# Narrow attention layers: weighted sum in fp32 with the values stationary, four heads side by side, instead of split halves with the probabilities stationary

**Trace summary.** One profiled execution on the slowest core, in us unless ns is written; L12 is line 12 of the kernel. 1 busy time (PEld: TensorE's weight loads), 2 busy tenths in 40 slices (PEclk: granted clock), 3 DMA queues, 4 the chain that ended last, 5 costly groups with the idle time before them and its releaser, 6 DMA issues.

```text
span 3003.7 us, 46653 instructions
## 1 busy us (share of the span) xinstructions
PE 2169.7 (72%) x16433; PEld 1366.3 (45%) x16433; DVE 1897.4 (63%) x4245; ACT 915.5 (30%) x1281; POOL 1002.6 (33%) x786
## 2 busy tenths in 40 slices
PE   3677776877587687687687379277877787777876
PEld 2243443434254354354345367154545555454554
DVE  3775758594867867867865442275764747575662
ACT  0332324241333333333334022032322323232331
POOL 2342435152334334334334032233322323342431
PEclk7576676867798898898899589657668587887887
DMA  6104040601000000000000233514135060404220
GB/s 151 29 26 40 1 64 1 109 1 65 22 1 1 9 1 1 9 1 1 8 1 10 78 122 103 94 42 63 30 33 71 3 109 2 64 14 51 36 29 28
DMA packets 74060, 114.60 MB, mean 38 GB/s; under 512 B 5356, under 2 KB 67180, under 8 KB 69752
## 3 DMA queue, kind: packets, MB, share of 16 engines
q1 hardware_dynamic: 70776, 107.56, 19.0%
q0 software_dynamic: 3072, 4.20, 0.7%
HBM read 86.54 MB, written 25.19 MB: 37 GB/s over the span
## 4 chain that ended last, share of the span: by engine, by line
PE 31%; issue 25%; DVE 22%; DMA 8%; POOL 7%; ACT 4%; SPq 3%; DVEq 0%; POOLq 0%; ACTq 0%
DMA KS<-parts 7%; PE PS L1535 4%; POOL PL L949 4%; PE PS L1625 3%; DVE NEG L857 3%; SPq L593 3%; DVE m_NEG L1454 2%; PE PS L1015 2%; PE PS L1947 2%; PE PS L1958 2%; DVE m_QS L1432 2%; POOL QKP L656 2%; PE PS L980 2%; PE PS L1589 2%; PE PS L1043 2%
## 5 line engine op out<-in xcount | busy, mean ns | idle before, releaser
L949 POOL TENSOR_TENSOR PL<-PT 128x512 f16<-128x512 f32 (+2 forms) x320 | 416.7, 1308 | 865.8 <-ACT PT L741 848.8
L857 DVE TENSOR_REDUCE NEG<-PS 128x1 f32<-128x512 f32 (+4 forms) x640 | 369.0, 605 | 206.1 <-PE PS L1015 143.4
L1015 PE MATMUL PS<-KS,QS 96*128 96x512 bf16 (+3 forms) x768 | 315.2, 455 | 238.1 <-DMA KS<-parts 109.6
L741 ACT ACTIVATE PT<-PS 128x1024 f32<-128x1024 f32 (+1 forms) x320 | 285.3, 895 | 405.6 <-PE PS L1043 271.3
L1043 PE MATMUL PS<-QS,KS 98*128 98x512 bf16 (+3 forms) x768 | 272.8, 457 | 57.1 <-ACT QS L732 56.3
L1275 POOL TENSOR_TENSOR m_PL<-m_PT 128x512 f16<-128x512 f32 x192 | 207.5, 1091 | 140.5 <-ACT m_PT L1341 136.1
L1015 PEld LDWEIGHTS PS<-KS,QS 96*128 96x128 bf16 x768 | 81.4, 115 | 347.1 <-DVE NEG L857 169.6
L1589 PE MATMUL PS<-m_KS,m_QS 128*128 128x512 f16 x256 | 122.4, 491 | 160.2 <-DVE m_NEG L1454 129.3
L732 ACT COPY QS<-PS 2x1024 bf16<-2x1024 bf16 x96 | 96.4, 1004 | 414.3 <-PE PS L1029 412.9
L911 DVE TENSOR_TENSOR TMP<-PS,G 128x512 f32<-128x512 f32 x48 | 33.2, 692 | 298.3 <-PE PS L1132 239.9
L1341 ACT ACTIVATE m_PT<-PS 128x512 f32<-128x512 f32 x256 | 150.3, 597 | 224.2 <-PE PS L1610 222.5
(11 more groups left out here) (228 smaller groups left out, 4345.7 us busy)
## 6 DMA issues: line engine op xcount, KB each, us to landing
parts<-QKP SPq DMA_DIRECT2D x36, 512.0 KB, 2.9
QS<-parts SPq DMA_DIRECT2D x72, 256.0 KB, 12.6
KS<-parts SPq DMA_DIRECT2D x72, 256.0 KB, 17.2
e_W<-in_w_fc1e SPq DMA_DIRECT2D x8, 1024.0 KB, 4.8
e_W<-in_w_fc2e SPq DMA_DIRECT2D x8, 1024.0 KB, 6.9
w_fc<-in_fc SPq DMA_DIRECT2D x6, 1024.0 KB, 13.4
w_ada<-in_ada SPq DMA_DIRECT2D x3, 1536.0 KB, 7.8
G<-gates SPq DMA_DIRECT2D x3, 1024.0 KB, 4.7
```

Source lines behind the costliest of these rows:

```text
L741: act.activation(n.PT[:, h % PB, b0:b0 + wd], PS[:, bank:bank + 2, :].rearrange("p a b -> p (a b)")[:, 0:wd], ACT.Exp, scale=L.scale).then ...
L857: dve.tensor_reduce(n.NEG[:, j, t0:t0 + nt], PS[:, k % 2, 0:nt * keys].rearrange("p (a b) -> p a b", b=keys), AX.X, ALU.max, negate=True). ...
L949: eng.tensor_tensor(n.PL[:, h % PB, c0:c1], n.PT[:, h % PB, c0:c1], high(n.PT, h)[:, c0:c1], ALU.subtract)\
L1015: mm = pe.matmul(PS[:, k % 2, col:col + nk], n.QS[0:KROWS, h, t * P:(t + 1) * P], n.KS[0:KROWS, h, k0:k0 + nk], start=True, stop=not L.causal)
```

**Old kernel.**

| | before |
|---|---|
| time, median of 3 runs | 2998.51 us (2998.01 to 2999.78) |
| the profiled execution, first to last instruction | 3003.7 us |
| TensorE busy (matmul / weight load) | 2169.7 us, 72% / 1366.3 us, 45% |
| VectorE busy | 1897.4 us, 63% |
| GpSimd busy | 1002.6 us, 33% |
| ScalarE busy | 915.5 us, 30% |
| mean granted TensorE clock | 0.777 of full speed |
| chain that ended last | TensorE 31%, issue 25%, VectorE 22%, DMA 8%, GpSimd 7%, ScalarE 4% |

**Reference program.**

```python
h = layer_norm(x) * (1 + scale) + shift
q, k, v = split(h @ w_qkv)                       # 16 heads of 16
attn = softmax(q @ k.T * hd ** -0.5)             # layer 2: in windows; layer 3: causal
o = attn @ v                                     # the part that the change touches
x = x + gate * (o @ w_proj + b_proj)
h2 = layer_norm(x) * (1 + scale2) + shift2
x = x + gate2 * (gelu(h2 @ w_fc1 + b1) @ w_fc2 + b2)
```

**Modification.** The low parts of the probabilities and of the values go, with the 16-bit views. The weighted sum is an fp32 matmul the other way round: the values of one head, padded from 17 to 32 columns, are the stationary operand, and PT streams, up to 512 queries at once. Four heads write four groups of 32 partitions of one PSUM bank. When four heads are complete, ScalarE copies the bank to SBUF (OU), TensorE turns it back with four fp32 transposes into the same bank, and VectorE divides from there. The ring of PT has six heads instead of three. HT shares its memory with OT, OU with TMP, and the weights of the wide layer are loaded after the last weighted sum of layer 0 instead of after its last values.

```diff
+VCOL = 32
+NPB = 6
+QUADS = HEADS // 4
...
-            n.HT = sb("HT", [P, C2, T], within=s)
             n.QKF = sb("QKF", [P, 2 * C2, T], within=s)
             n.QKP = sb("QKP", [P, 3, 2 * C2, T], BF16, within=s)
-            n.VF = sb("VF", [P, TT, HEADS, VW], within=s)
+            n.VF = sb("VF", [P, TT, HEADS, VCOL], within=s)
             n.XB = sb("XB", [P, TT, D], within=s)
             n.TMP = sb("TMP", [P, TT, D], within=s)
             n.QS = sb("QS", [KMAX, HEADS, T], BF16, within=s)
             n.KS = sb("KS", [KMAX, HEADS, T], BF16, within=s)
-            n.VP = sb("VP", [P, TT, HEADS, 2, VW], F16, within=s)
             n.NEG = sb("NEG", [P, 2, TT], within=s)
             n.NEGP = sb("NEGP", [P, 2, TT, 2], BF16, within=s)
-            n.PT = sb("PT", [P, PB, TT * T], within=s)
-            n.PL = sb("PL", [P, PB, TT * T], F16, within=s)
-            n.OLO = sb("OLO", [P, 2, TT, VW], within=s)
-            n.OSUM = sb("OSUM", [P, 2, TT, VW], within=s)
-            n.RS = sb("RS", [P, 2, TT], within=s)
+            n.PT = sb("PT", [P, NPB, TT * T], within=s)
+            n.OU = n.TMP[:, 0:2, :].rearrange("p a d -> p (a d)")
+            n.RS = sb("RS", [P, TT, 4], within=s)
             n.ON = sb("ON", [P, TT, D], within=s)
             n.OT = sb("OT", [P, C2, T], within=s)
-            n.XN2, n.HT2 = n.ON, n.OT
+            n.XN2 = n.ON
+            n.HT = n.HT2 = n.OT
...
-        sp.wait_ge(L.s_v_ready, L.past["v_ready"] + B * TT)
+        sp.wait_ge(L.s_pv_done, L.past["pv_done"] + B * HEADS)
         load_wide_weights(sp, g, g.L[1])
...
+        pool.memset(n.VF[:, :, :, VW:VCOL], 0.0)
...
-            low_parts(pool, g, L, i, h, L.low_pool, L.s_lo_pool)
...
+        def output_rows(u):
+            act.wait_ge(L.s_pv_done, L.past["pv_done"] + i * HEADS + 4 * u + 4)
+            if u > 0:
+                act.wait_ge(L.s_o_turned, L.past["o_turned"] + i * QUADS + u)
+            act.copy(n.OU[:, :], PS[:, 6, :]).then_inc(L.s_o_rows, 1)
...
-                if h >= PB:
-                    act.wait_ge(L.s_pv_done, L.past["pv_done"] + i * HEADS + h - PB + 1)
+                if h >= NPB:
...
+            if p % 2 == 0 and p >= 2:
+                output_rows(p // 2 - 1)
+        output_rows(QUADS - 1)
...
-        link(dve.tensor_tensor(
+        dve.tensor_tensor(
             n.VF[:, t, :, 0:HD], PS[:, 6 + t // 2, t % 2 * D:(t % 2 + 1) * D].rearrange("p (h d) -> p h d", d=HD),
-            L.rows[:, ROW_BV, :].rearrange("p (h d) -> p h d", d=HD), ALU.add), wait=t == TT - 1)
+            L.rows[:, ROW_BV, :].rearrange("p (h d) -> p h d", d=HD), ALU.add).then_inc(L.s_v_ready, 1)
     for c in range(2 * C2):
         dve.wait_ge(L.s_qk_r1, L.past["qk_r1"] + b * 4 + c + 1)
         dve.tensor_copy(n.QKP[:, 1, c, :], n.QKF[:, c, :]).then_inc(L.s_qk_mid, 1)
-    for t in range(TT):
-        link(dve.tensor_copy(n.VP[:, t, :, 0, :], n.VF[:, t, :, :]), wait=t == TT - 1)
-    for t in range(TT):
-        dve.tensor_tensor(n.VP[:, t, :, 1, :], n.VF[:, t, :, :], n.VP[:, t, :, 0, :],
-                          ALU.subtract).then_inc(L.s_v_ready, 1)
...
-        def outputs(p):
-            dve.wait_ge(L.s_pv_done, L.past["pv_done"] + i * HEADS + 2 * p + 2)
-            ov = PS[:, 6, 0:2 * TT * 2 * VW].rearrange("p (a s d) -> p a s d", s=2, d=VW)
-            olo, osum = (x[:, :, :, :].rearrange("p h t d -> p (h t) d") for x in (n.OLO, n.OSUM))
-            link(dve.tensor_copy(olo, ov[:, :, 1, :]))
-            dve.tensor_tensor(osum, ov[:, :, 0, :], olo, ALU.add).then_inc(L.s_o_free, 1)
-            dve.wait_ge(L.s_o_free, L.past["o_free"] + 1 + i * PAIRS + p + 1)
-            link(dve.reciprocal(n.RS[:, :, :], n.OSUM[:, :, :, HD]))
-            for j in (0, 1):
-                h = 2 * p + j
-                dve.tensor_tensor(n.ON[:, :, HD * h:HD * (h + 1)], n.OSUM[:, j, :, 0:HD],
-                                  n.RS[:, j, :].unsqueeze(2).to_broadcast([P, TT, HD]), ALU.mult).then_inc(L.s_on, 1)
+        def outputs(u):
+            dve.wait_ge(L.s_o_turned, L.past["o_turned"] + i * QUADS + u + 1)
+            ov = PS[:, 6, :].rearrange("p (t e d) -> p t e d", e=4, d=VCOL)
+            link(dve.reciprocal(n.RS[:, :, :], ov[:, :, :, HD]))
+            dve.tensor_tensor(n.ON[:, :, 4 * HD * u:4 * HD * (u + 1)].rearrange("p t (e d) -> p t e d", d=HD),
+                              ov[:, :, :, 0:HD], n.RS[:, :, :].unsqueeze(3).to_broadcast([P, TT, 4, HD]), ALU.mult)\
+                .then_inc(L.s_o_free, 1)
...
-            low_parts(dve, g, L, i, h, L.low_dve, L.s_lo_dve)
             if h + LEAD < HEADS:
                 maxima(h + LEAD, range(split, NA))
-            if h % 2 == 1 and h > LAG:
-                outputs((h - LAG) // 2)
+            if h % 4 == 2 and h >= 6:
+                outputs(h // 4 - 1)
             if 4 <= h < 9 and not last:
                 norm_in(dve, g, L, link, i + 1, [h - 4])
             elif 4 <= h < 9 and L.next:
                 norm_in(dve, g, L.next, link, 0, [h - 4])
-        outputs(PAIRS - 1)
+        outputs(QUADS - 1)
...
-        def weigh(h, t):
-            if t == 0 and h == 0 and last and L.next:
+        def weigh(u, k):
+            if u == 0 and k == 0 and last and L.next:
                 pe.wait_ge(L.next.s_ms, L.next.past["ms"] + 1)
-            if t == 0 and h % 2 == 0:
-                pe.wait_ge(L.s_o_free, L.past["o_free"] + i * PAIRS + h // 2 + 1)
-            if t == 0:
-                head = i * HEADS + h + 1
-                pe.wait_ge(L.s_lo_dve, L.past["lo_dve"] + head * len(L.low_dve))
-                pe.wait_ge(L.s_lo_pool, L.past["lo_pool"] + head * len(L.low_pool))
-            c0 = ((h % 2) * TT + t) * 2 * VW
-            ks = L.keys_of[t]
-            for k in ks:
-                a = L.at[k, t]
-                for part, weights in enumerate((high(n.PT, h), n.PL[:, h % PB, :])):
-                    mm = pe.matmul(PS[:, 6, c0:c0 + 2 * VW], weights[:, a:a + P],
-                                   n.VP[:, k, h, :, :].rearrange("p s d -> p (s d)"),
-                                   start=k == ks[0] and part == 0, stop=k == ks[-1] and part == 1)
-            if t == TT - 1:
-                mm.then_inc(L.s_pv_done, 1)
+            if k == 0:
+                pe.wait_ge(L.s_b_free, L.past["b_free"] + (i * HEADS + 4 * u + 4) * NS)
+                pe.wait_ge(L.s_o_free, L.past["o_free"] + i * QUADS + u + 1)
+            q0, nq, a = L.span[k]
+            for e in range(4):
+                h = 4 * u + e
+                mm = pe.matmul(PS[VCOL * e:VCOL * (e + 1), 6, q0:q0 + nq], n.VF[:, k, h, :],
+                               n.PT[:, h % NPB, a:a + nq], start=k == 0, stop=k == TT - 1)
+                if k == TT - 1:
+                    mm.then_inc(L.s_pv_done, 1)
+        def turn_rows(u):
+            pe.wait_ge(L.s_o_rows, L.past["o_rows"] + i * QUADS + u + 1)
+            for t in range(TT):
+                mm = pe.transpose(PS[:, 6, t * P:(t + 1) * P], n.OU[:, t * P:(t + 1) * P], g.ident[:, :])
+            mm.then_inc(L.s_o_turned, 1)
         pe.wait_ge(L.s_qk_ready, L.past["qk_ready"] + i * 192 + 192)
         pe.wait_ge(L.s_v_ready, L.past["v_ready"] + i * TT + TT)
                 if h + LEAD < HEADS:
                     first_scores(h + LEAD, range(q * NA // TT, (q + 1) * NA // TT))
                 second_scores(h, [s for s in range(NS) if s * TT // NS == q])
-                if h >= LAG and q > 0:
-                    weigh(h - LAG, q - 1)
                 if q == 1 and h % 2 == 1 and h + 1 < HEADS:
                     turn_maxima(h // 2 + 1)
-            if h >= LAG:
-                weigh(h - LAG, TT - 1)
-        for h in range(HEADS - LAG, HEADS):
-            for t in range(TT):
-                weigh(h, t)
-        pe.wait_ge(L.s_on, L.past["on"] + i * HEADS + HEADS)
+                if h >= 4 and h % 4 == 0 and q >= 2:
+                    weigh(h // 4 - 1, q - 2)
+                if h >= 4 and h % 4 == 1 and q < 2:
+                    weigh(h // 4 - 1, q + 2)
+                if h >= 4 and h % 4 == 2 and q == 1:
+                    turn_rows(h // 4 - 1)
+        for k in range(TT):
+            weigh(QUADS - 1, k)
+        turn_rows(QUADS - 1)
+        pe.wait_ge(L.s_o_free, L.past["o_free"] + 1 + i * QUADS + QUADS)
```

More of the change, by code:

```diff
@@ L58, in config @@
     c = Space()
-    c.name, c.causal, c.eps, c.gelu, c.scale, c.dve_links = name, causal, eps, gelu, HD ** -0.5, 78
+    c.name, c.causal, c.eps, c.gelu, c.scale, c.dve_links = name, causal, eps, gelu, HD ** -0.5, 58
     wt = window // P
@@ L80, in config, with narrow_totals @@
                 c.at[k, t] = c.b_base[s] + col + P * t - q0
[L82 to L88, removed]
+    c.span = {k: (q0, n, c.b_base[s] + col) for s, slot in enumerate(c.b_slots) for k, col, q0, n in slot}
+    c.total = narrow_totals(len(c.a_slots), len(c.b_slots))
     return c
-def narrow_totals(na, ns, n_low_dve, n_low_pool):
+def narrow_totals(na, ns):
     per_batch = dict(
```

(29 more changed lines are left out.)

**Outcome.** Run time went down by 4.2%.

| | before | after |
|---|---|---|
| time, median of 4 runs | 2999.15 us (2998.01 to 3000.78) | 2874.19 us (2868.99 to 2881.26) |
| the profiled execution | 3003.7 us | 2867.2 us |
| TensorE matmul / weight load busy | 2169.7 / 1366.3 us | 2099.1 / 1209.8 us |
| VectorE busy | 1897.4 us | 1502.4 us |
| GpSimd busy | 1002.6 us | 586.6 us |

The ratio is 0.958, with a 95% interval of 0.9562 to 0.9598: 125 us less.

What follows compares the result with a forecast made beforehand. VectorE (88 us) and TensorE (79 us) were taken to bound narrow attention together, 110 us per layer-0 batch. From 2998 us, attention saves 144 and joints 48, the tail costs 48: 2854, say 2850 us, range 2715 to 2985.

Steps and rivals of the forecast that it cites:

- VectorE sheds some 30 of 88 us in a batch of layer 0: VectorE, layer 0 batch: 12.1 us of low parts, most of 11.3 us of divisions, about 9 of 11.0 us of casts go.
- The guess that GpSimd's activity was what lengthened the cast: Attention, VectorE: the eight-element cast takes 1569 ns because GpSimd works at the same time; about 9 of its 11.0 us go.
- fp32 streaming: Weighted sum on TensorE, layer 0 batch: 128 records, 55 us serial, 14 side by side; at worst some 25 us above 14.
- The way to the other side: Four heads' fp32 matmuls run serially, clock near 0.64; layer-0 batch gains 60 us TensorE work against 15 removed; 3120 us; slower 0.17.
- The old short matmuls: Old weighted sum, layer 0 batch: 512 short matmuls of 193 ns, heavily overlapped, about 15 us, replaced by the fp32 streaming.
- 12 us saved in each of the 12 batches' attention: Attention of the 12 narrow batches: about 12 us saved in each, 144 us in all.
- longer tail: End of each narrow batch's attention: last four heads, copy, turn and division cost 4 us each, 48 us in all.
- the joints: Joints of the narrow batches: no longer making VP saves about 4 us each, 48 us in all.

**Why the prediction was right.**

The prediction was 2850 us, faster; measured were 2874 us. Here are the kernels that were timed, against about 3000 us for the one before, and what their traces show for the narrow layers: attention in layers 0, 2 and 3, and the stretch from there to the last MLP matmul, in us, each summed over its batches.

| kernel | time | layer 0 | layer 2 | layer 3 | MLP, all |
|---|---|---|---|---|---|
| before | 2999 | 415.9 | 263.8 | 300.4 | 627.9 |
| changed | 2874 | 365.9 | 217.7 | 300.6 | 597.7 |
| changed, GpSimd busy as before | 2973 | 427.8 | 247.7 | 301.1 | 594.9 |
| changed, one head after another | 3165 | 504.5 | 291.6 | 387.6 | 587.8 |
| changed, one bf16 pass, without the low halves | 2843 | 340.5 | 223.6 | 274.2 | 619.8 |
| before, GpSimd's subtractions out | 2849 | 326.2 | 221.3 | 278.8 | 624.2 |
| before, all subtractions out, all matmuls kept | 2777 | 300.1 | 207.6 | 251.8 | 613.3 |
| before, no low parts of the probabilities at all | 2774 | 300.8 | 202.6 | 251.1 | 626.9 |

**The main cause.** The kernel got faster because the subtractions that made the low halves went, GpSimd's first of all. Taking GpSimd's alone out of the old kernel gave 2849 us, 154 us less; putting nearly the same amount of GpSimd work into the new kernel (387 us of 417), with no other engine waiting for it, brought it back to 2973 us, 99 of its 125 us. GpSimd made VectorE's small instructions on SBUF wait until its own had ended (a cast of 128x8 elements: 1569 ns before, 174 ns after), and those stand between the score maxima and the second scores, head pair after head pair. With that work put in, TensorE was also granted a lower clock, 0.64 instead of 0.81 in the same batch, and that made up more of the loss in layer 0 (40 of 62 us) than its idle time did. How the other 55 us of the 154 come about isn't separated: in the old kernel the weighted sum also waited for GpSimd's halves. Layer 3 is where this shows, for there that work cost nothing in the new kernel, but taking GpSimd's subtractions out of the old one gave 22 us.

**"VectorE sheds some 30 of 88 us in a batch of layer 0."** Right, and too low by a fifth: 90.3 to 51.8 us, 39 us. The guess that GpSimd's activity was what lengthened the cast was right and is shown.

**"fp32 streaming: 14 us if the four heads run side by side, 55 if not."** Right about the mechanism, and near at both ends. They run side by side (32 records of 512 columns in 3.64 us, against 8 in 3.62 us when they share a column group), and TensorE is busy with them for 18.6 to 20.6 us in a batch of layer 0. Forced one after another the busy time is 55.4 us and the kernel takes 3165 us. The way to the other side was priced at 3120 us, with the clock near 0.64; it was 0.82 to 0.89 in layer 0, so the price came near with one of its conditions wrong. The old short matmuls, put at about 15 us, were 22 us of busy time at their clock of 0.56 to 0.64, so the new sum keeps TensorE busy no longer than the old one did, though at a higher clock.

**"12 us saved in each of the 12 batches' attention, less 4 us each for a longer tail", 96 us in all.** The total came out at 95.9 us in the two traces, by luck. How 30 us less on VectorE become 12 us of time was not worked out, and the distribution was wrong: where 8 us a batch were expected, layer 0 gave 12.5, layer 2 11.5 and layer 3 none. Layer 0's rows were carried over to layers that were not read. In layer 3 the cast took 286 ns before, where it took 1449 in layer 0, and putting GpSimd's work into the new kernel lengthened nothing there. Taking all low parts of the probabilities out gave layer 3 about 12 us a batch (300.4 to 251.1 us over four), and the new form took exactly that back (300.6).

**The saving and the price were both too small, and offset each other.** Predicted were 144 us saved in attention and 48 lost again by the tail. The runs show 227 us for the low parts of the probabilities alone, and 100 us for the new form, in which what the joints gave is already counted. This is the term that was mis-sized, and that the total came near is luck. By the traces the new form costs 130 us in attention against the old form without low parts (884 against 755 us) and gets 29 back in the MLP stretches and 9 elsewhere. Of the 130, 40 are the longer ends of the batches: 3.4 us each, near the 4 predicted. But that is against a kernel whose ends the removal had shortened; against the kernel before, the ends grew by 0.9 us a batch. The price left out lies in grouping by four heads, with the copy and the turning back: even with a single bf16 pass the new form stays 69 us above the old one without low parts (2843 against 2774 us). In attention that is 84 us, of which 21 are the ends and 63 lie within the batches, and 16 come back outside attention. What in the grouping makes up the 63 wasn't tried and stays open, and so does the part of the ring of six heads.

**"4 us at each joint, 48 us, from no longer making VP" (the values' high and low parts).** The size nearly held (30 us in the MLP stretches, 10 outside both kinds of stretch), the cause in part didn't. With one bf16 pass VP isn't made either, yet the twelve MLP stretches take 619.8 us, against 627.9 before and 597.7 in the changed kernel: at most 8 of the 30 us are VP. The rest goes with the clock, which was 0.92 to 0.93 in ten of the twelve MLP stretches of before and 0.97 to 1.00 in nine of the twelve after. Streaming two fp32 records instead of one bf16 record is worth 22 us in these stretches (597.7 against 619.8). But nothing peculiar to fp32 is needed: the old form with all its 16-bit matmuls and no subtractions, which still makes VP, had 0.95 to 0.97 in the first three batches of layer 0 and took 613.3 us. The 10 us outside come with the new form, VP among it: the four kernels with it took 1385 to 1389 us there, the four without it 1394 to 1401. The later load of the wide layer's weights belongs to it too and wasn't tried alone.

**Why TensorE's matmuls were not the point.** Half of the old weighted sum's matmuls, 2176 of them and 180 us of busy time, cost 3 us when put back (2777 against 2774 us). They overlap, and with them the granted clock was higher: attention took 5 us more and the MLP stretches 13.5 us less.

**What to carry to other kernels.**

Before work is put on GpSimd to relieve VectorE, look in the timeline for small VectorE instructions on SBUF that end together with a GpSimd instruction: their mean in the lines view (1569 ns for eight elements) gives it away. Where they stand in a dependent chain, GpSimd work that nothing waits for can still cost time: 387 us of it cost 99 us here, nearly all in layers 0 and 2. When a change both removes something and puts a new form in its place, time the removal alone as well: here 2774 us with the old form show that the new one gives 100 us away, which "faster by 4%" would have hidden, though that kernel leaves the low halves out of the sum and so computes something coarser. Read every kind of stage before multiplying one stage's saving by their number.

**What the runs showed of the hardware.**

- Four fp32 matmuls with 32 stationary columns each, in four groups of 32 output partitions, run fully side by side when the four follow one another key block by key block: 32 records of 128x512 in 3.64 us, against 8 in 3.62 us when one head's key blocks come all in a row and share a column group. That order alone made 2874 or 3165 us.
- VectorE's SBUF-to-SBUF casts, adds and multiplies of a few elements wait for a running GpSimd instruction to end (1.64 us and 1.79 us instead of 0.15 to 0.17; in the kernel before, all 87 casts and subtractions of 128x8 that began at least 0.25 us before the end of a GpSimd instruction ended 25 to 32 ns after it), while its 640 maxima, read from PSUM, took 605 ns on average before, 608 after, and 608 with GpSimd loaded again. The Trainium skill, "SBUF — State Buffer", section Who interferes with whom, calls the port pair that the two engines share an exclusive lock and says that reductions on this chip never contend; both agree with these rows, though the rows don't tell whether the maxima were spared as reductions or because they read PSUM.
- Adding matmul work can pay some of itself back: two fp32 records instead of one bf16 record raised the granted clock in the batches read from 0.69 to 0.81 (layer 0) and from 0.62 to 0.79 (layer 2), not in layer 3 (0.79 and 0.77), and the twelve MLP stretches took 597.7 us instead of 619.8. Putting 2176 16-bit matmuls back into the old form raised it from 0.74 to 0.83 over layer 0, and the MLP stretches took 613.3 us instead of 626.9.
